# Third layer of a four-layer cross-attention kernel: bias keys and values folded into weights' sums, query bias and norm offset carried by a row of ones

### Which function is being tuned?

```
h = layer_norm(x, ln_scale, ln_offset)
qh = (h @ wq + bq)            # 16 heads of 128
kh = (ctx @ wk + bk);  kh = concatenate([kh, bias_k])     # 64 keys + 1
vh = (ctx @ wv + bv);  vh = concatenate([vh, bias_v])
weights = softmax(qh . kh / sqrt(128))
x = x + (weights . vh) @ wo + bo
```

### What was edited?

The bias key is subtracted from every key, so that its own score is zero, and the bias value from every value, with the bias value's product with wo added to the output bias. The subtractions are made in the biases of keys and values (`db3`), the output bias sum in `vs3`. The norm's scale is multiplied into wq on GpSimd (`scale`); wq's first dimension is dropped against the others (`centre`), and a column of ones in its place in the normed rows carries wq . offset + bq (the `offset` step), since a normed row sums to zero. The products for the bias key, query bias and bias value in attention, the bias products and DRAM round trip of the head stage go. In attention, the weight of the bias key is the 65th column of each head in `p3`, the normalised weights go to `pn3`, and the norm's scale and offset no longer are applied by ScalarE.

```diff
-            def head_rest(m):
-                h = m % H3
-                for n, (a, b) in enumerate(PARTS):
-                    mm(ps[0:H3, 7, 0:D], head_weights(m, a)["bias_v"], head_weights(m, b)["wo"],
-                       start=h == 0 and n == 0, stop=h == H3 - 1 and n == len(PARTS) - 1)
-                w = bun[m % BUNS]
-                for mt in range(KT):
-                    last = mm(ps[:, 3, mt * H3 + h:mt * H3 + h + 1], w[:, 2 * D + mt * P:2 * D + (mt + 1) * P],
-                              w[:, SPLIT:SPLIT + 1], start=True, stop=True)
-                last.then_inc(EH["rest"].sem, 1)
-
-            def bias_products(a):
...
+            def bias_row(a):
+                wait(DH["bias_sum"], (a + 1) * H3 - 1)
+                mm(ps[:, 7, 0:D], const("minus_half").broadcast_to([P, P]), vs3[:, :], start=True, stop=True).then_inc(EH["rest"].sem, 1)
...
                 def turn_normed(i, k, first=False):
                     wait(D3t["normed"], i, k)
                     wait(A3["normed"], i, k - 1)
-                    wait(D3t["bias_read"], i, k - 1 - first)
...
-                def scores_bias(t):
-                    for kt in range(KT):
-                        mm(ps[:, 6, D:D + H3], hT[t][:, kt, :], gb3[:, kt, :], start=kt == 0, stop=False)
-                    return mm(ps[:, 6, D:D + H3], const("half").broadcast_to([P, P]), bb3[:, :], start=False, stop=True)
...
                     for c in range(2):
                         for kt in range(KT):
-                            mm(ps[:, 2 * t + c, :], hT[t][:, kt, :], g3[:, kt, bass.ds(b, 1), c * 512:(c + 1) * 512],
-                               start=kt == 0, stop=False)
-                        last = mm(ps[:, 2 * t + c, :], sel3[:, b:b + 1].broadcast_to([P, P]), bt3[:, c * 512:(c + 1) * 512],
-                                  start=False, stop=True)
...
+                            last = mm(ps[:, 2 * t + c, :], hT[t][:, kt, :], g3[:, kt, bass.ds(b, 1), c * 512:(c + 1) * 512],
+                                      start=kt == 0, stop=kt == KT - 1)
...
-                    tr(ps[0:H3, 7, D:D + P], p3[t][:, KEYS3:KEYS3 + H3], ident).then_inc(E3["turned_bias"].sem, 1)
...
                     if half:
-                        mm(o, pb3[:, :], vb3[:, :], start=False, stop=True).then_inc(E3["out"].sem, 1)
+                        last.then_inc(E3["out"].sem, 1)
...
             def rounded(m, part):
                 act.wait_ge(dma_bun[m % BUNS], 16 * (m // BUNS + 1))
-                wait(EH["values" if part == 0 else "rest"], m - 2)
+                wait(EH["values" if part == 0 else "out"], m - 2)
+                if part:
+                    wait(DH["centred"], m)
                 cols = slice(0, FIRST) if part == 0 else slice(FIRST, SPLIT)
                 copy(wh3[m % 2][:, cols], bun[m % BUNS][:, cols]).then_inc(AH["rounded"].sem, 1)
...
-            def bias_keys(m):
-                h = m % H3
+            def head_columns(m):
+                w = bun[m % BUNS]
                 dve.wait_ge(dma_bun[m % BUNS], 16 * (m // BUNS + 1))
-                wait(DH["bias_keys"], m - 1)
-                for kt in range(KT):
-                    v.tensor_tensor_reduce(uv3[:, :], bun[m % BUNS][:, kt * P:(kt + 1) * P], bun[m % BUNS][:, SPLIT + 4:BUN],
-                                           1.0, 0.0, ALU.mult, ALU.add, u3[:, kt, h:h + 1]
-                                           ).then_inc(DH["bias_keys" if kt else "bias_keys_first"].sem, 1)
-                    if kt == 0:
-                        wait(DH["bias_keys_first"], m)
+                wait(AH["own_high"], m - 2, 1)
+                wait(DH["values"], m - 2)
+                v.tensor_tensor(db3[m % 2][:, :], w[:, SPLIT:SPLIT + 2], w[:, SPLIT + 2:SPLIT + 4], ALU.subtract
+                                ).then_inc(DH["differences"].sem, 1)
+                wait(DH["offset"], m - 1)
+                v.tensor_tensor_reduce(uv3[:, :], w[:, WQ + 1:WQ + 1 + LN_ROW], so3[:, LN_ROW:2 * LN_ROW], 1.0, 0.0,
+                                       ALU.mult, ALU.add, w[:, WQ:WQ + 1]).then_inc(DH["offset"].sem, 1)
+                if m % H3:
+                    wait(DH["bias_sum"], m - 1)
+                    v.scalar_tensor_tensor(vs3[:, :], w[:, WO:SPLIT], w[:, SPLIT + 3:SPLIT + 4], vs3[:, :], ALU.mult, ALU.add
+                                           ).then_inc(DH["bias_sum"].sem, 1)
+                else:
...
+            def centre(m):
+                w = bun[m % BUNS]
+                wait(GH["scaled"], m)
+                v.tensor_scalar(w[:, WQ + 1:WQ + D], w[:, WQ + 1:WQ + D], w[:, WQ + D:WQ + D + 1], None, ALU.subtract
+                                ).then_inc(DH["centred"].sem, 1)
...
                 for m in range(first, end):
                     if m + 1 < end:
-                        own_low(m + 1, "keys", 0, 0, SPLIT + 1, kh)
-                    if m + 2 == end:
-                        bias_parts(a)
+                        own_low(m + 1, "keys", 0, 0, kh)
                     if m + 2 < end:
-                        bias_keys(m + 2)
+                        head_columns(m + 2)
                     head_out(m)
                     if m + 1 < end:
-                        own_low(m + 1, "values", 1, 4, SPLIT + 2, vh)
-                    if m == first + BUNS + 1:
-                        bias_scalars(a)
+                        own_low(m + 1, "values", 1, 4, vh)
+                    if m + 2 < end:
+                        centre(m + 2)
...
-                    own3("bias_read", i, k, v.tensor_copy(sk3[t][:, :], ps[:, 6, D:D + H3]))
-                    own3("max", i, k, v.tensor_reduce(mx3[t][:, :], sc, X, ALU.max))
-                    own3("max_bias", i, k, v.tensor_tensor(mx3[t][:, :], sk3[t][:, :], mx3[t][:, :], ALU.max))
...
+                    own3("max", i, k, v.tensor_reduce(mx3[t][:, :], sc, X, ALU.max, negate=True))
+                    wait(G3["weights"], i, k - 2)
+                    own3("floor", i, k, v.tensor_scalar(p3[t][:, :, SC], mx3[t][:, :], 0.0, None, ALU.min))
...
+            def scale(m):
+                wait(DH["offset"], m)
+                w = bun[m % BUNS][:, WQ + 1:WQ + 1 + D]
+                g.tensor_tensor(w, w, so3[:, 0:D], ALU.mult).then_inc(GH["scaled"].sem, 1)
...
+                for m in range(first, end):
+                    if m + 1 < end:
+                        low(m + 1, 1)
+                    if m + 2 < end:
+                        scale(m + 2)
+                        low(m + 2, 0)
```

More of the change, by code:

```diff
@@ L394, in build @@
-        DH.update(tallies("heads_dve", own_dve, keys=1, values=1, products=1))
+        EH = counting_on(E0, keys="q", values="scores", scores="turned_a", out="heads", rest="projected")
+        DH = counting_on(D0t, out="q_low", offset="masked", centred="normed", small="maxima", bias_sum="eps", differences="mean",
+                         ctx_low="stats")
+        DH.update(tallies("heads_dve", own_dve, keys=1, values=1))
         AH = counting_on(A0, scores="heads_turned", out="normed_turned")
@@ L406, in build @@
+        dma_ln = sem("loaded_ln_rows")
+        E3 = tallies("attn_pe", own_pe, normed=2, scores=2, turned_a=2, turned_b=2, out=2)
+        D3t = tallies("attn_dve", own_dve, stats=2, mean=2, eps=2, normed=2, max=2, floor=2, shifted=2, sum=2, inverse=2, rows=2)
+        A3 = tallies("attn_act", own_act, normed=2, weights=2, copied_a=2, copied_b=2)
         G3 = tallies("attn_pool", own_pool, root=2, bias=2, weights=2)
@@ L600, in _ @@
             settle(sp)
[L601 to L618, removed]
+            sp.dma_start(so3[:, :], io["ln_rows"][0, :].partition_broadcast(P)).then_inc(dma_ln, 16)
+            for m in range(2 * H3):
+                if m >= BUNS:
+                    wait(GH["low"], m - BUNS, 1)
+                    wait(DH["bias_sum"], m - BUNS)
+                sp.dma_start(bun[m % BUNS], io[f"heads{m // H3}"][m % H3, :, :]).then_inc(dma_bun[m % BUNS], 16)
+                if m == H3 + BUNS - 1:
+                    sp.dma_start(so3[:, :], io["ln_rows"][1, :].partition_broadcast(P)).then_inc(dma_ln, 16)
+            wait(GH["low"], 2 * H3 - 1, 1)
+            wait(DH["bias_sum"], 2 * H3 - 1)
             sp.dma_start(m3["raw_a"], io["m3a"]).then_inc(dma_m3, 16)
@@ L1132, in turn_normed @@
                     wait(A3["normed"], i, k - 1)
-                    wait(D3t["bias_read"], i, k - 1 - first)
+                    if first:
+                        for t in (DH["out"], AH["out"]):
+                            pe.wait_ge(t.sem, t.end((a + 1) * H3))
+                    else:
+                        for move, tile in feed(a, i, k - 4) if k >= 4 else feed(a, i - 1, k - 2):
+                            if move == "T":
+                                pe.wait_ge(AM[1]["xc"].sem, AM[1]["xc"].at(0, tile))
                     for kt in range(KT):
@@ L1136, in turn_normed, with scores @@
                     last.then_inc(E3["normed"].sem, 1)
-                def scores_bias(t):
```

(98 more changed lines are left out.)

157 lines of the change are left out of this document (52 added, 105 removed).

### What does the profiler show before the change?

The page is one execution under the profiler, slowest core; times in us unless marked ns, Lnnn a source line. Parts: engine busy times, 40 slices in busy tenths (PEclk is TensorE's granted clock), DMA queues, the critical chain, the costliest instruction groups (busy, mean ns, idle before and its releaser), DMA issues.

```text
span 1252.8 us, 19733 instructions
## 1 busy us (share of the span) xinstructions
PE 1146.3 (92%) x7112; PEld 839.2 (67%) x7112; DVE 754.9 (60%) x1576; ACT 621.0 (50%) x1151; POOL 451.1 (36%) x435
## 2 busy tenths in 40 slices
PE   5988977799999789997999899997999999998898
PEld 3776754466655457775888577766888576666677
DVE  5788854566777253445667666653666666675543
ACT  1666652366665454552777333223776332344543
POOL 3677765432321041212444132332444123334231
PEclk9998988899999989998999899998999899999999
DMA  8100007966770111000232100000222100000001
GB/s 283 17 1 2 1 15 110 126 109 91 106 107 6 68 34 57 2 1 1 79 96 78 61 1 1 1 1 1 78 97 78 71 1 1 1 1 1 18 18 34
DMA packets 37814, 58.09 MB, mean 46 GB/s; under 512 B 13398, under 2 KB 30390, under 8 KB 35414
## 3 DMA queue, kind: packets, MB, share of 16 engines
q1 hardware_dynamic: 35510, 56.04, 20.0%
q10 hardware_dynamic: 2208, 0.79, 0.3%
HBM read 47.30 MB, written 9.27 MB: 45 GB/s over the span
## 4 chain that ended last, share of the span: by engine, by line
PE 71%; POOL 9%; DVE 8%; issue 6%; ACT 4%; DMA 2%; SPq 1%; POOLq 0%; DVEq 0%; ACTq 0%
PE ps L1189 8%; PE ps L1158 7%; PE ps L1052 7%; PE ps L945 5%; PE ps L1015 5%; PE ps L840 4%; PE ps L1063 3%; POOL p L2066 3%; PE ps L1073 3%; PE ps L744 3%; PE ps L807 3%; PE ps L1016 2%; PE ps L821 2%; PE ps L1180 2%; PE ps L859 1%
## 5 line engine op out<-in xcount | busy, mean ns | idle before, releaser
L1715 DVE TENSOR_REDUCE nm<-ps 128x1 f32<-128x320 f32 x256 | 114.6, 486 | 53.2 <-PE ps L807 50.8
L2229 POOL TENSOR_TENSOR p<-p,sm 128x1024 f32<-128x1024 f32 x32 | 60.8, 1901 | 208.0 <-DVE sm L1959 208.0
L2214 POOL TENSOR_TENSOR wl<-bun_m,wh 128x512 fp32r<-128x512 f32 x64 | 85.3, 1335 | 123.6 <-ACT wh L1235 123.5
L1158 PE MATMUL ps<-g,hT 128*128 128x512 f32 x256 | 128.3, 625 | 0.0
L1189 PE MATMUL ps<-v,pT 128*128 128x256 f32 x512 | 119.3, 385 | 2.2 <-ACT pT L1235 1.5
L1189 PEld LDWEIGHTS ps<-v,pT 128*128 128x128 f32 x512 | 94.3, 190 | 20.0 <-ACT pT L1235 8.6
L1235 ACT ACTIVATE pT<-ps 128x512 f32<-128x512 f32 (+1 forms) x144 | 74.3, 559 | 48.0 <-PE ps L994 26.1
L1015 PE MATMUL ps<-wb,hid_high 128*128 128x512 f32 x256 | 96.7, 416 | 0.0
L1238 ACT ACTIVATE pT<-ps 128x512 f32<-128x512 f32 x160 | 85.3, 607 | 15.5 <-PE ps L821 15.3
L1238 ACT ACTIVATE p<-p 128x1024 f32<-128x1024 f32 (+1 forms) x64 | 68.2, 1065 | 49.6 <-DVE p L1951 40.9
L1235 ACT ACTIVATE pb<-ps 16x128 f32<-16x128 f32 x32 | 8.5, 266 | 164.4 <-PE ps L1175 164.4
(11 more groups left out here) (254 smaller groups left out, 2924.2 us busy)
## 6 DMA issues: line engine op xcount, KB each, us to landing
bun_m<-in_heads SPq DMA_DIRECT2D x32, 586.0 KB, 3.7
ks<-k_parts SPq DMA_DIRECT2D x48, 160.0 KB
qs<-q_parts SPq DMA_DIRECT2D x48, 128.0 KB
q_parts<-qp SPq DMA_DIRECT2D x8, 384.0 KB, 9.1
k_parts<-kp SPq DMA_DIRECT2D x8, 384.0 KB, 7.7
w<-in_w SPq DMA_DIRECT2D x2, 1024.0 KB, 7.2
xr<-in_x SPq DMA_DIRECT2D x1, 2048.0 KB, 20.1
out<-xr SPq DMA_DIRECT2D x16, 128.0 KB, 1.7
```

The costliest lines, as they stand in the source:

```text
L1158: mm(ps[:, 2 * t + c, :], hT[t][:, kt, :], g3[:, kt, bass.ds(b, 1), c * 512:(c + 1) * 512], start=kt == 0, stop=False)
L1715: v.tensor_reduce(nm1[i % 2][:, t, h:h + 1], ps[:, u % 2, 0:KEYS1], X, ALU.max, negate=True).then_inc(D1t["maxima"].sem, 1)
L2214: g.tensor_tensor(wl3[m % 2][:, cols], bun[m % BUNS][:, cols], wh3[m % 2][:, cols].bitcast(F32), ALU.subtract).then_inc(GH["low"].sem, 1)
```

### How fast was the old version?

| | before |
|---|---|
| time, median of 3 runs | 1252.36 us (1249.13 to 1254.16) |
| span of the profiled execution, which is its own time | 1252.8 us |
| TensorE (PE) matmul busy | 1146.3 us, 92% |
| VectorE (DVE) busy | 754.9 us, 60% |
| ScalarE (ACT) busy | 621.0 us, 50% |
| GpSimd (POOL) busy | 451.1 us, 36% |
| share of the chain that ended last | PE 71%, POOL 9%, DVE 8%, issue 6%, ACT 4% |

### Did it help?

Faster: a run takes 4.2% less time than it did.

| | before | after |
|---|---|---|
| median | 1252.5 us (4 runs, 1249.13 to 1254.16) | 1198.45 us (4 runs, 1195.16 to 1204.96) |
| ratio | | 0.9577, 95% interval 0.9548 to 0.9605 |
| span of the profiled execution | 1252.8 us | 1193.4 us |

A forecast was written before the change was run, and what follows sets the result against it. TensorE was taken to bound both changed parts of the third layer, with a VectorE-ScalarE loop then holding the heads: 1252 - 50 - 7 + 24 + 4 + 4 = 1227 us, range 1198 to 1248.

The forecast's parts named there:

- Attention: Third layer's attention: bias rows, two small products and a small transpose go, 1.56 us in each of 32 tiles, 50 us gained.
- Bias products at the end of the head stages: End of each head stage: the bias products and the wait for their split go, 7 us gained for both stages.
- The loop in the head stage: Head stage: VectorE's centring, ScalarE's rounding and copies, VectorE's low keys take 7.2 us a head for 6.4, 24 us lost.
- the collisions: Head stage: work of GpSimd and VectorE in each other's way, 4 us added.
- the 0.3 us for handing over: Head stage loop: some 0.3 us a head for handing over, added to VectorE's 4.5 and ScalarE's 2.4 us.
- What starts a head stage: Start of each head stage: GpSimd's scaling of the first head delays it, 4 us lost in all.

### Why the gain was twice the forecast

**The cause of the gain.** Of 59.4 us between the two traces, 54.7 lie in the two attention stages (343.4 to 288.6 us). With TensorE's bias products put back on zeros, those stages took 40.0 us more; with VectorE's five 16-column steps and the waits for them put back, 18.6 more; with both, 56.6 more, and the kernel took 1256.4 us, a ratio of 1.002 to the kernel before. So the main cause is TensorE's time in the bias products, 40 us, and the second one is the small steps on VectorE that TensorE had to wait for.

**Attention, forecast 50 us.** The forecast added 1.56 us a tile for the products that go (what it called products with the bias keys at the end of the scores are those of the query bias; its length for them holds). A steady tile went from 9.92 to 8.34 us, 1.58 less: the step held to 0.02 us. It took all 32 tiles as steady, though. At the ends of a stage and in tiles mixed with MLP work the products filled pauses, and they were worth 40 us instead of 50. What made up for it stood in the forecast without a price: the steps of VectorE. They cost nothing in a steady tile (8.33 us with them put back). In the kernel before they cost time in the opening of each attention stage, from its first product to the first one with the values: 22.1 us, against 14.7 and 15.0 with the products alone put back, which is 14.6 us for both stages. TensorE waited 3.0 us in each opening, 1.8 for VectorE's read of the bias scores and 1.15 for ScalarE's scaled rows, and behind these waits its granted clock was 0.50 for 4 us, so that four score products took 3.55 us for 1.80. In tiles mixed with MLP work the same read held TensorE up by only 1.7 us. With the products and VectorE's steps put back, but not ScalarE's work, the opening and the tile behind it took 31.2 and 30.3 us, against 24.7 and 25.0 with the products alone and 31.9 and 32.0 before: most of it is VectorE's steps. The sum of 50 came close to 54.7 by two errors that cancel.

**Bias products at the end of the head stages, forecast 7 us with their wait.** In the kernel before, TensorE spent 1.82 us on them in each stage, went on with twelve products of the head, and in the first stage then waited 0.57 us for the split of their result:

```profile
687.58 1.89 PE L1092 MATMUL ps<-cT,u 128*16 128x512 f32 x4
689.40 0.39 PE L1073 MATMUL ps<-wh,vh_high 128*128 128x256 f32 x1
...
691.65 0.74 PE L1052 MATMUL ps<-cp_high,wh 128*128 128x512 f32 x2 [0.57 <-DVE bun_m L1881]
```

After the change TensorE waits there for the last head's low keys, 1.77 and 1.85 us. The distance from the last head but one to the last fell from 9.25 to 8.18 and from 8.74 to 7.98 us, so all that came of this term is 1.8 us for both stages. No run tried it alone.

**The loop in the head stage, forecast 24 us given back.** This is the step that failed, by its size: the forecast priced the loop at 7.2 us a head, and it takes 6.20. The loop exists as forecast: centring on VectorE, rounding on ScalarE, copy of the scores, copy of the keys, low keys on VectorE, and VectorE's round again. Doing the centring twice made each head 0.26 us longer, the distance between the two passes, and the kernel 1208.05 us; TensorE's pauses took up nothing. But a head took 6.38 us before, so a loop of 6.20 us is no loss but a gain of 5 us over 28 heads, where 24 us were to be given back. This miss of 29 us is as large as that of the whole forecast by the medians (1227 for 1198.45 us). Between the two traces the forecast missed by 34 us: beside the loop, attention gave 5 us more, the collisions and the start cost 5.5 us less, and the bias products gave 5 us less.

Three errors made it 7.2 us. First, VectorE's part was its mean busy time per head of before, 4.3 us, plus 0.2, and that mean held waiting. The groups of VectorE in the head stage of before, 610 to 700 us (behind the first bar of each: busy us, mean ns), and the same stage after, 600 to 690 us:

```profile
L1857 DVE CUSTOM_DVE_ANT_0 bun_m<-bun_m 128x128 f32<-128x128 f32 x24 | 18.4, 768 | 0.4
```

```profile
L1799 DVE SCALAR_TENSOR_TENSOR vs<-bun_m,vs 128x256 f32<-128x256 f32 x14 | 6.7, 481 | 0.0
L1795 DVE CUSTOM_DVE_ANT_0 bun_m<-bun_m,so 128x257 f32<-128x257 f32 x14 | 5.9, 420 | 0.0
L1808 DVE TENSOR_SCALAR bun_m<-bun_m 128x255 f32<-128x255 f32 x14 | 4.8, 345 | 0.0
L1792 DVE TENSOR_TENSOR db<-bun_m 128x2 f32<-128x2 f32 x14 | 2.1, 151 | 0.0
```

The old reduction had a median of 292 ns over both head stages and a mean of 768 in this one: many of the 24 started under GpSimd's subtraction of the low part and lasted until its end, up to 1435 ns. Two a head made 1.5 us, of which 0.9 was waiting. The new steps of VectorE cost 481 + 420 + 345 + 151 = 1.4 us a head, nearly as much as the old work did with its waits, and more than the 0.6 us it cost alone; but in the order of the change they begin while GpSimd stands, and so VectorE's busy time per head fell (60.55 us over 14 heads before; 55.02 over 14.5 after). The forecast had even added 4 us for more of such collisions, where there were fewer. Second, it added up the lengths of rows. The row of the low keys is 0.75 us long and VectorE's next step starts 0.67 us after it; the scores' two copies are 1.07 us long and the next copy starts 0.95 us after them. By starts, VectorE's part is 3.98 us for the forecast's 4.5, and ScalarE's 2.22 for 2.4. Third, the 0.3 us for handing over is not there as an addition: the two parts by starts already make 6.20 us.

The Trainium skill, page "SBUF — State Buffer", section "Who interferes with whom", has it that a VectorE instruction with two SBUF inputs and a GpSimd instruction that reads SBUF exclude each other, and that the one that comes second blocks for the whole of the other. The traces agree: with GpSimd's low part moved ahead of its scaling, a VectorE subtraction of two columns took 1057 ns for 151, each head 7.07 to 7.25 us for 6.20, and the kernel 1227.9 us.

**What starts a head stage, forecast 4 us.** TensorE's pause before the first product went from 4.42 to 5.78 us and from 4.34 to 5.49 us, 2.5 us in all.

**What stays open.** TensorE alone would need 5.7 us a head (an estimate, 6.38 less the 0.71 us of the head's bias products), 14 us less over both stages. With the loop opened by another order on ScalarE and GpSimd the kernel took 1206.5 us: VectorE was busy 20 us longer in a head stage, mostly under GpSimd's work, and its heads took 5.7 us where its two-column subtraction was not held up and 6.5 where it was. The gain of the open loop alone over a whole stage wasn't measured.

### What carries over to other kernels?

A product of 16 columns or one of a bias row costs a TensorE that never pauses its full start distance in every tile (1.6 us of 9.9 here), so a term that can be folded into data made once per layer can be worth the work it moves to other engines; where the engine would have paused, the same product costs nothing, so count only the steady tiles (52 us by the tile became 40). Small steps that another engine must wait for cost nothing in steady tiles and show at the start of a stage, where the granted clock can fall behind a wait. When an order of work closes a loop through two engines, walk the loop by distances between starts, in undisturbed rows; a mean busy time holds the waits of its own old neighbours. And a VectorE step of two columns that reads both its inputs from SBUF was cheap (0.15 us) only when no subtraction of GpSimd's was running: look at what lies beside such a step in time before moving either.

### What did the runs show of the hardware?

What a blocked VectorE instruction costs was set by GpSimd's instruction and not by its own size. The subtraction of two columns took 0.15 us alone and 1.01 to 1.19 us when it started 0.1 us after a GpSimd subtraction of 512 columns, ending with it; the copy out of PSUM of 1024 columns took 1.23 us in all 32 heads, beside GpSimd's scaling in the changed kernel as well as nearly clear of GpSimd's work in some heads of the kernel before. Swapping two instructions on GpSimd, of the same work, moved the kernel by 29 us.

The granted clock doesn't fall each time behind the same pauses. After waits of 0.6, 0.9 and 1.6 us on TensorE, the same attention code ran on at a granted clock of 1.00 with a tile of 8.34 us, or at 0.83 to 0.84 with one of 9.84 or 10.03 us: the lower clock came in the first attention stage of the changed kernel, and in the second one with GpSimd's two instructions swapped.
